# Sync-queue transfers and the first weight casts placed in the common order of threads, in a four-layer graph network on eight cores

## The edit

SyncE walks the same string now. Two threads are added, 18 (letter i, the bounces and brings that are left) and 19 (letter j, loads of adjacency, weights and constants). Each load step begins with a wait for as many exponentials as stand ahead of it in the string; so do the first four casts on GpSimd (letter f), in place of two waits on `top_in`. The waits on `top_in` on SyncE go. The string is rewritten; the other engines' instructions keep their sequence. Counted from the new string, the exponentials waited for are: j1 10 (adjacency of stream 1), j2 10, j3 11, j4 11, j5 23, j6 24, j7 24, j8 25, j9 25; f1 0, f2 7, f3 19, f4 20.

```diff
@@ threads
+        stack_steps = 5 * [""]
+        load_steps = 9 * [""]
...
+                   copy_steps, stack_steps, load_steps]
+        EXPS, CASTS, LOADS = 3, 15, 19
...
+        tiles_at = {CASTS: [], LOADS: []}
         for s in order:
+            if s in tiles_at:
+                tiles_at[s].append(done[EXPS])
...
+        def after_tiles(eng, s, k):
+
+            if tiles_at[s][k]:
+                eng.wait_ge(exp_done, tiles_at[s][k])
@@ SyncE
-                bounce_out(sp, 0, 1)
-                sp.wait_ge(top_in, 16)
-                for w in range(2):
-                    sp.wait_ge(bounced[0] if w else q0_bounced, 16 * 2)
-                    bring(0, 1, w)
-                load_adj(1)
-                sp.wait_ge(mask_ready[0], 1)
-                for w, W in enumerate((L2W, L2attn, L3W)):
-                    load_weight(W_TAIL, w, W, loaded["tail"] if w else loaded["l2w"])
-                sp.dma_start(l2b_col[:, :], L2b.rearrange("(c p) -> p c", p=P),
-                             allow_slow_non_contiguous=True).then_inc(loaded["l2w"], 16)
-                load_weight(W_UP, 0, W1[0], loaded["up"])
-                sp.wait_ge(top_ready, 1)
-                sp.dma_start(KS[1][K_STACK:K_STACK + 1, :, :], KS[0][K_STACK:K_STACK + 1, :, :]).then_inc(stack_in[0][1], 16)
-                for m in range(2):
-                    bounce_out(sp, 1, m)
-                sp.wait_ge(top_in, 16 * 2)
-                sp.wait_ge(bounced[1], 16 * 4)
-                for m in range(2):
                     for w in range(2):
-                        bring(1, m, w)
-                sp.wait_ge(row_max, 2 * TILES)
-                load_weight(W_DOWN, 0, W2[0], loaded["down"])
...
+                def stacks():
+                    bounce_out(sp, 0, 1)
+                    for w in range(2):
+                        sp.wait_ge(bounced[0] if w else q0_bounced, 16 * 2)
+                        bring(0, 1, w)
+                    yield
+                    sp.wait_ge(top_ready, 1)
+                    sp.dma_start(KS[1][K_STACK:K_STACK + 1, :, :], KS[0][K_STACK:K_STACK + 1, :, :])\
+                      .then_inc(stack_in[0][1], 16)
+                    bounce_out(sp, 1, 0)
+                    yield
+                    bounce_out(sp, 1, 1)
+                    yield
+                    sp.wait_ge(bounced[1], 16 * 4)
+                    for m in range(2):
+                        for w in range(2):
+                            bring(1, m, w)
+                        yield
+
+                def loads():
+                    def begin(k):
+                        after_tiles(sp, LOADS, k)
+
+                    begin(0)
+                    load_adj(1)
+                    yield
+                    begin(1)
+                    sp.wait_ge(mask_ready[0], 1)
+                    load_weight(W_TAIL, 0, L2W, loaded["l2w"])
+                    sp.dma_start(l2b_col[:, :], L2b.rearrange("(c p) -> p c", p=P),
+                                 allow_slow_non_contiguous=True).then_inc(loaded["l2w"], 16)
+                    yield
+                    begin(2)
+                    load_weight(W_TAIL, 1, L2attn, loaded["tail"])
+                    load_weight(W_TAIL, 2, L3W, loaded["tail"])
+                    yield
+                    begin(3)
+                    load_weight(W_UP, 0, W1[0], loaded["up"])
+                    yield
+                    begin(4)
+                    sp.wait_ge(row_max, 2 * TILES)
+                    load_weight(W_DOWN, 0, W2[0], loaded["down"])
+                    yield
...
+                weave(lambda s: idle(len(thread)), lambda: [idle(len(t)) for t in threads[2:18]] + [stacks(), loads()])
@@ GpSimd
                     def casts():
-                        cast_block(W_TAIL, 2, L3W)
-                        yield
-                        pool.wait_ge(top_in, 16)
-                        cast_block(W_UP, 0, W1[0])
-                        yield
-                        pool.wait_ge(top_in, 16 * 2)
-                        cast_block(W_DOWN, 0, W2[0])
-                        yield
-                        cast_block(W_UP + 1, 0, W1[1])
-                        yield
+                        early = ((W_TAIL, 2, L3W), (W_UP, 0, W1[0]), (W_DOWN, 0, W2[0]), (W_UP + 1, 0, W1[1]))
+                        for k, block in enumerate(early):
+                            after_tiles(pool, CASTS, k)
+                            cast_block(*block)
+                            yield
```

More of the change, by code:

```diff
@@ L76 @@
 QUERY_UNIT = 16.0
[L80 to L90, removed]
+ORDER = ("f5596656965a9696a65ib96a65b656a665aa6656a67762c23553226c36236236553692c63f64c526",
+         "c63c64c5526236c366ccc2jcj3ccj72752j3ic32b66ebccccbi43e52e623563e262365ei3265236f",
+         "436f6i52623563265236cj36j462c2j7748c3j85c6j352862368348h862823553466626553263666",
+         "2d32d43deee5265e23632642683d832d237d34223d3e788d28234838d2238382234032234e30h223",
+         "302423032230340224h838320023e0322403382238f3084h88e004e8088808088808eg0e10101110",
+         "101111001eef111f0ee000eg01100000001000010101010100e00010g0010001e1e011111ee11101",
+         "11111010111111011100111110010e0010011101010010101111011e0110110100001000e0g0e000",
+         "000ee00e0ee00e0001000010010111g0111g1111110011111101111011111001110001ee00101011",
+         "10010011001111101g0101110000000000001000000g000100001000001101011111110111101111",
+         "11111110111101110100100100001001000000001011010111111010111111110110100000101000",
+         "101111001101001101011111111")
 def build(nc, x, adj, Wq, Wk, Wv, Wo, attn_w, attn_b, W1, b1, W2, b2, g1, beta1, g2, beta2,
@@ L323, in build @@
         copy_steps = STREAMS * steps("", "")
+        stack_steps = 5 * [""]
+        load_steps = 9 * [""]
         threads = [thread, thread, score_steps, exp_steps, weigh_steps, row_steps, maxima_steps, top_steps, sum_steps,
                    qk_0_steps, v_0_steps, mask_steps, front_1_steps, query_steps, split_steps, cast_steps, beta_steps,
-                   copy_steps]
+                   copy_steps, stack_steps, load_steps]
+        EXPS, CASTS, LOADS = 3, 15, 19
         def held(o, k):
@@ new lines, in loads @@
+                def loads():
[21 more added lines that the diff above has]
+                    yield
+                    begin(5)
+                    load_const(a_bc[:, 0:L1N, :, :], bcast(attn_w.rearrange("l (a d) -> l a d", a=2)))
+                    load_const(ab_bc[:, 0:L1N], bcast(attn_b))
+                    load_const(a_bc[:, L1N, :, :], bcast(L3a.rearrange("(a d) o -> a (d o)", a=2)))
+                    yield
+                    begin(6)
+                    for c in range(ND):
+                        load_const(g1_col[:, :, c], g1[:, c * P:c * P + P].rearrange("l p -> p l"), small=True)
+                        load_const(beta1_col[:, :, c], beta1[:, c * P:c * P + P].rearrange("l p -> p l"), small=True)
+                        load_const(b2_col[:, :, c], b2[:, c * P:c * P + P].rearrange("l p -> p l"), small=True)
+                    yield
+                    begin(7)
+                    for l in range(L1N):
+                        load_const(b1_col[:, l, :], b1[l].rearrange("(c p) -> p c", p=P), small=True)
+                    load_const(l2b_bc[:, :], bcast(L2b))
+                    yield
+                    begin(8)
+                    sp.dma_start(g2_bc[:, :, :], bcast(g2)).then_inc(g2_ready, 16)
+                    sp.dma_start(beta2_bc[:, :, :], bcast(beta2)).then_inc(g2_ready, 16)
+                    yield
@@ L800, in heads @@
                         + [qk_0(), v_0(), idle(len(mask_steps)), front_1(), idle(len(query_steps)), splits(), casts(),
-                           betas(), copies()]
+                           betas(), copies()] + [idle(len(t)) for t in threads[18:]]
                 self_mask, norm = pool_parts(pool, Reader(pool))
@@ L1690, in heads @@
                             maxima(), idle(len(top_steps)), sums(), idle(len(qk_0_steps)), idle(len(v_0_steps)), masks_1(),
-                            front_1(), query(), idle(len(split_steps)), idle(len(cast_steps)), idle(len(beta_steps)), copies()]
+                            front_1(), query(), idle(len(split_steps)), idle(len(cast_steps)), idle(len(beta_steps)), copies()] + [idle(len(t)) for t in threads[18:]]
                 def add_output(s):
```

## The program it belongs to

```python
h = jnp.maximum(_layernorm(x, axis=-1), 0.0)
# L0, on graph b, 8 heads of 32
q, k, v = heads(h @ Wq), heads(h @ Wk), heads(h @ Wv)
scores = jnp.einsum('bhnd,bhmd->bhnm', q, k) / sqrt_dk
scores = jnp.where(adj.astype(bool)[:, None], scores, -jnp.inf)
out = jnp.einsum('bhnm,bhmd->bhnd', softmax(scores, axis=-1), v)
x = x + jax.nn.relu(merge_heads(out)) @ Wo
# L1, three times: rank-1 masked attention, layernorm, then
h = layernorm(x + agg, g1[l], beta1[l])
ff = jax.nn.gelu(h @ W1[l] + b1[l], approximate=False) @ W2[l] + b2[l]
x = layernorm(h + ff, g2[l], beta2[l])
# L2: scores (h@W.T+b) attn (h@W.T+b).T, masked softmax, elu; L3: rank-1, masked softmax, elu
```

## The kernel as it stood

| | |
|---|---|
| time, median of 3 | 436.23 us (436.21 to 438.33) |
| the profiled execution's own time | 434.69 us |
| its span, slowest core (5) | 433.0 us; the other cores 426.8 to 432.8 |
| granted TensorE clock, by core | 0.941 to 0.971 of full speed |
| TensorE matmul busy | 375.1 us, 87% |
| VectorE busy | 309.9 us, 72% |
| ScalarE busy | 249.7 us, 58% |
| GpSimd busy | 107.3 us, 25% |

### Profiler output for the unedited kernel

How to read it: one execution, slowest core, us unless ns; L and a number is a source line. 1 busy time by engine, 2 the same in 40 slices (tenths; PEclk the granted TensorE clock), 3 DMA queues, 4 the chain that set the end, 5 groups by cost and what they waited for, 6 DMA issues and landing times. The chain is left out here.

```text
span 433.0 us, 7738 instructions; the slowest of 8 cores (426.8 to 433.0 us)
## 1 busy us (share of the span) xinstructions
PE 375.1 (87%) x2690; PEld 244.0 (56%) x2690; DVE 309.9 (72%) x910; ACT 249.7 (58%) x454; POOL 107.3 (25%) x146
## 2 busy tenths in 40 slices
PE   5899599999898099989669999939999998989784
PEld 5443234355237066756557775738666774757673
DVE  5898364824837965596899677699637659979776
ACT  2355355554782475546767545857756445765785
POOL 3432060400363180430323522044120202021000
PEclk9999889999999679999989999987999999999899
DMA  7626969780016034020000300000000000000002
GB/s 198 187 66 107 285 189 169 204 183 2 1 12 138 0 44 55 7 92 2 0 2 1 98 2 1 2 0 2 2 2 0 2 2 1 2 0 2 2 0 99
DMA packets 22807, 23.36 MB, mean 54 GB/s; under 512 B 7136, under 2 KB 18544, under 8 KB 22512
## 3 DMA queue, kind: packets, MB, share of 16 engines
q1 hardware_dynamic: 18432, 19.57, 15.8%
q0 software_dynamic: 4208, 3.28, 6.1%
q10 hardware_dynamic: 128, 0.02, 0.0%
HBM read 22.96 MB, written 3.15 MB: 60 GB/s over the span
## 5 line engine op out<-in xcount | busy, mean ns | idle before, releaser
L1850 DVE TENSOR_TENSOR arena<-g_full,arena 128x512 f16<-128x512 f32 x48 | 34.2, 718 | 48.0 <-ACT g_full L1503 36.3
L1503 ACT ACTIVATE arena<-U,b_col 128x512 f16<-128x512 f32 x48 | 33.0, 687 | 52.0 <-PE U L440 49.4
L419 POOL TENSOR_TENSOR rstd<-ve,minus_half 128x4 f32<-128x4 f32 x20 | 20.9, 1046 | 156.0 <-DVE mean_neg L565 155.8
L1336 ACT ACTIVATE arena<-U 128x512 f32<-128x512 f32 x64 | 36.3, 601 | 32.2 <-PE U L884 30.5
L440 PE MATMUL Y<-weights_hi,arena 128*128 128x256 f16 x192 | 52.3, 273 | 0.0
L439 PE MATMUL Y<-weights_lo,arena 128*128 128x256 f16 x192 | 52.3, 273 | 0.0
L438 PE MATMUL Y<-weights_hi,arena 128*128 128x256 f16 x192 | 52.3, 273 | 0.0
L438 PE MATMUL G<-arena 128*128 128x256 f16 x160 | 45.0, 281 | 3.8 <-DVE arena L1895 1.7
L439 PE MATMUL G<-arena 128*128 128x256 f16 x160 | 44.9, 281 | 0.0
L440 PE MATMUL G<-arena 128*128 128x256 f16 x160 | 44.8, 280 | 0.0
L438 PE MATMUL U<-hT_hi,weights_hi 128*128 128x512 f16 x112 | 42.5, 380 | 0.4
(11 more groups left out here) (285 smaller groups left out, 910.5 us busy)
## 6 DMA issues: line engine op xcount, KB each, us to landing
arena<-in_L_gnn_W SPq DMA_DIRECT2D x5, 1024.0 KB, 6.0
weights_hi<-in_L_gnn_W POOLq DMA_DIRECT2D x6, 512.0 KB, 9.7
qk_parts<-arena SPq DMA_DIRECT2D x8, 256.0 KB, 2.8
arena<-qk_parts SPq DMA_DIRECT2D x12, 128.0 KB, 6.3
z<-in_adj SPq DMA_DIRECT2D x1, 1024.0 KB, 10.7
probs<-in_adj SPq DMA_DIRECT2D x1, 1024.0 KB, 12.2
mask_self<-in_L_gnn_W SPq DMA_DIRECT2D x1, 1024.0 KB, 11.3
out<-x SPq DMA_DIRECT2D x4, 256.0 KB, 2.4
```

The source lines that it names most:

```text
L1336: nc.scalar.activation(PT[:, i % (2 * HG), :], U[i % 2][:, :], ACT.Exp, scale=SCALE)\
L1503: nc.scalar.activation(dst, U[c % 2][:, :], ACT.Gelu, bias=b1_col[:, l, c:c + 1]).then_inc(g_ready[s], 1)
L1850: v.tensor_tensor(GL[:, c % RING, :], G32[:, c % 2, :], GH[:, c % RING, :], ALU.subtract)\
```

## Expected

TensorE was taken to bound the stage, stopped by one transfer, stream 1's adjacency. Gaining 1.1 us, losing 0.5 us, with a little less low-clock time, made 0.8 us: 436.2 - 0.8 = 435.4 us, in 432.8 to 438.6 us.

## Timing with the edit

Slower: a run takes 1.2% more time than it did.

The kernel after took 441.64 us (median of 6 runs, 440.44 us at the lowest) beside 436.39 us for the kernel before: ratio 1.0117, 95% interval 1.0091 to 1.0142. That is 1.2% slower, some 5 us, where 435.4 us was forecast. Measured a second time, beside runs of its own of the kernel before, the ratio was 1.0092 (1.0061 to 1.0122). A time in this text is the median of all runs of a kernel, and a ratio leaves out the runs in which the cores of a die ran longer at a lower granted clock, so that it is not the quotient of two medians.

A forecast was written before the change was run, and what follows sets the result against it.

The forecast's parts named there:

- one landing time: Stream 1's adjacency, on which VectorE waits 5.89 us and TensorE 5.23 us: its landing was taken as about the whole effect.
- the sum: Adjacency landing: 1.1 us gained, 0.5 us lost, a little less low-clock time; 0.8 us in all, 436.2 to 435.4 us.
- that TensorE and ScalarE keep the sequence of their instructions: All through the kernel: taken as unchanged, without a term or size in the prediction.
- the later issue costs little: Adjacency load of stream 1: issued 3.0 us later into DMA engines full at 230 GB/s, costing 0.5 us.
- the weight loads' absence gives more back: Behind the adjacency load: two 256 KB weight loads wait for the eleventh exponential; half of 2.2 us, 1.1 us, gained.
- the predicted 0.6 us: Stream 1's mask, made from the adjacency: it was to come about 0.6 us earlier.
- The strongest way to a slower kernel that the prediction named: Adjacency keeps 12.2 us from issue to landing, lands 3.0 us later: 439.2 us; chance of over 0.5% slower 0.19.

## Looking back

### Why the prediction was wrong

The prediction took the change for one landing time, that of stream 1's adjacency, which is made into the mask that TensorE waits for. It had the load issued later into full DMA engines, gained 0.8 us on balance and said 435.4 us. The order of the computation had no term in the sum. The kernel took 441.64 us beside 436.39 us, 1.2% more.

**The step that failed is one without a term: that TensorE and ScalarE keep the sequence of their instructions.** It was put at nothing, from the words about the change and not from the string that orders all engines. The new string, without the two new letters, is not the old one. With that string alone, and no transfer, wait or cast changed, the kernel took 441.98 us beside 438.2 us, ratio 1.0098 (1.0069 to 1.0127). Measured from the start of the mask, it came 5.29 us later at the first feed-forward than the kernel before, and the whole change came 5.33 us later. The main cause of the slower kernel is the new sequence of the engines' instructions.

**It has two parts.** The first lies at the very wait that the prediction looked at. TensorE used to do six matmuls of stream 1's key projection ahead of the transposes that wait for the mask; now they stand behind them. TensorE stands still instead, 4.76 us against 3.13 us on one core, and does the six afterwards at a granted clock of 0.50, 1.2 GHz, at 0.43 us each where they had taken 0.22 us: 6 x 0.43 = 2.6 us, of which 2.2 us are left at the 17th exponential. With that move of TensorE alone the kernel took 439.05 us beside 438.2 us, ratio 1.0031 (1.0013 to 1.0049), and its trace showed 2.15 us. The second part comes 70 us behind the mask: ScalarE does copies and exponentials of the first rank-1 attention ahead of exponentials that TensorE waits for, since each of them frees the bank for the next scores. On one core TensorE waits for these for 1.9 us in three waits, and for 1.2 us for another copy of ScalarE, where the kernel before had 0.2 us of both. With those moves of ScalarE alone the kernel took 441.45 us beside 438.2 us, ratio 1.0089 (1.0053 to 1.0125), and its trace showed 2.81 us.

**That the later issue costs little, and the weight loads' absence gives more back, was right; both sizes were too small.** Over five executions with the old transfers and three with the new ones, the load of the adjacency is issued 3.8 us later, measured from the first exponential. It waits 1.64 us for its first packet instead of 4.05 us, so the first packet comes 1.4 us later, where the prediction had 0.5 us. The DMA engines are no longer full everywhere when it is issued: on one core their share is 0.14 in the last full microsecond before its first packet. From the first packet to the last it takes 5.43 us instead of 7.27 us, with half as many packets of other transfers in its queue (351 to 447 instead of 732 to 792), so it gains 1.8 us, where the prediction had 1.1 us. The two errors cancel: the mask comes 0.5 us earlier against the predicted 0.6 us, and that nearness is luck. The strongest way to a slower kernel that the prediction named, a load that keeps its 12.2 us and so lands 3 us later, did not happen; its 439.2 us would have been too little as well. The Trainium skill (DMA: Bandwidth & Descriptors, "Queues, rings and completion order") says that each DMA engine consumes the descriptors of one issuing engine's queue in the order of its ring. By that rule a load issued early stands behind what is queued ahead of it, and the traces agree: 4.05 us to its first packet when issued early, 1.64 us when issued late.

**The transfers as a whole gained more than the sum gave them.** The sum had 0.8 us. With the transfers, casts and waits of the change and the old sequence the kernel took 436.23 us beside 438.2 us, ratio 0.9962 (0.9943 to 0.9981): 1.7 us, between 0.8 and 2.5 us. The time is that of the slowest of eight cores. The mean core gained 0.6 us (431.87 beside 432.44 us), and the slowest stood 2.5 us above the mean instead of 3.5 us. The prediction had no term for how far the cores lie apart; why they lie closer together is open.

**The rest.** A half that gains 0.4% was bound to one that loses 1.0%. They need not add to the tenth: side by side the whole change measured 1.0092 (1.0061 to 1.0122) and the sequence alone 1.0116 (1.0091 to 1.0141), with intervals that overlap and a mean core that took the same time in both.

### What to carry to other kernels

Where one string, list or priority orders the work of all engines, take the new letters out and compare what is left, engine by engine, before anything is costed: a schedule that was written anew for transfers may have moved computation too. Independent work is worth most ahead of an instruction that is known to wait, because it fills the wait; behind it, it is paid for, here with 2.2 us for six matmuls of 0.22 us each at the high clock. An engine with slack can still set the pace if its instructions free the banks of the one that bounds the stage: put those that free a bank ahead of its other work. Here their order alone cost 2.8 us on an engine that was busy for 58% of the span.

### What the runs showed of the hardware

A 1 MB load issued 3 to 4 us later into busy DMA engines started its reader no later (7.2 to 8.0 us from issue to reader instead of 11.4 to 12.0 us); the issue times alone would have told the opposite. Its first packet moved 1.64 us after the issue instead of 4.05 us, and with half the packets of other transfers in its queue it was through in 5.43 us instead of 7.27 us.

Some cores run at half clock for a stretch ahead of the mask (granted clock 0.50 from 34 to 42 us). On such a core the ninth exponential came at 47.3 and 47.6 us, on the others at 40.1 to 43.4 us; in both profiled executions, before and after, it was one core of eight. The start of the mask differs between cores by 5.3 us before (47.5 to 52.8 us) and 7.3 us after (47.3 to 54.7 us), as much as the effects sought here, so events were measured from the mask on each core and not from the start of the span.
